# Weights, side input and output in transposed layout, quantisation on VectorE

### What is the reference?

```python
# per layer: decayed sums of exp(F)*F and of exp(F), forward and backward in time
num = nf + nb - ekv + euk * F
den = df + db - ek + euk
y = sigmoid(x) * (num / max(den, 1e-8)) * (0.8 + 0.2 * tf)      # tf = sigmoid(sum(cond))
# layer 0: x1 = x + top-1 of 8 experts (softmax gate), low rank A and Bw, times 4
# layer 1:
def absmean_quant(w):
    scale = mean(abs(w))
    return sign(w) * (abs(w) >= scale * 0.7)
h = gelu(y @ absmean_quant(w1).T + b1)
out = x1 + h @ absmean_quant(w2).T + b2
```

### What does the change do?

F, w1, w2 and the output get their layouts outside the device program: F arrives with channels on the partitions, w1 and w2 arrive transposed, and the output leaves with channels on the partitions. The conditions are repeated on all partitions within the small vectors' load. TensorE keeps the transposes of x. ScalarE makes one sign pass and keeps the absolute values; VectorE forms each quantised weight in four passes of 1,024 columns. VectorE adds bias and x1 to the last product on the way out of PSUM, where ScalarE made six plain copies and GpSimd added the bias before. The output scale moves from the values to the sigmoid and the mask. Three `h_high` go from VectorE to ScalarE.

```diff
-            act.dma_start(cond_rows[:, :], cond).then_inc(cond_loaded, 16)
             act.dma_start(vec[:, :], vectors).then_inc(vec_loaded, 16)
...
             def key_exp(b):
-                act.wait_ge(FT_psum, F_read(b))
-                act.activation(ek_raw[:, b], chunked(F_bank[b]), ACT.Exp).then_inc(ek_exp, 1)
+                act.wait_ge(F_loaded[b], 16)
+                act.activation(ek_raw[:, b], FT[:, b], ACT.Exp).then_inc(ek_exp, 1)
...
+            def signs(k):
+                act.wait_ge(w_loaded[k], 16)
+                act.activation(w_sign[:, k], w_nat[:, k], ACT.Sign).then_inc(w_sign_ready, 1)
...
-            result(act, 0)
             gelus(2, 0)
             act.preload_act_table_set("natural_log_exp_and_others")
             log_den(1, 3)
             reciprocal(1, 3)
-            result(act, 1)
             act.preload_act_table_set("gelu_and_others")
+            h_high(act, 2, 0)
             gelus(2, 1)
             h_high(act, 2, 1)
             gelus(2, 2)
             gelus(2, 3)
+            h_high(act, 2, 2)
             gelus(3, 0)
+            h_high(act, 3, 0)
...
+            def quantise(k, half):
                 dve.wait_ge(thr_ready, 1)
+                dve.wait_ge(w_sign_ready, k + 1)
...
+                dve.scalar_tensor_tensor(into, part[0], bank[DVE_BANK][:, THR_AT + k:THR_AT + k + 1], part[1],
+                                         ALU.is_ge, ALU.mult).then_inc(wT_ready[2 * k + half], 1)
...
+            clip_first_keys(dve, 0)
             forward_chunk(0, 0, DEN, 0)
+            output_scales()
...
             select_expert(1, 0)
+            quantise(0, 0)
...
             select_expert(2, 1)
+            quantise(0, 1)
...
             own_keys(1, 2)
+            quantise(1, 0)
...
             xin_high(dve, 1)
+            quantise(1, 1)
...
             backward(1, 3, DEN)
+            result(0, 0)
+            result(0, 1)
             backward(1, 3, NUM)
             add_den(1, 3)
             add_num(dve, 1, 3)
-            h_high(dve, 2, 0)
             times_tanh(dve, 3)
...
             h_low(dve, 2, 1)
-            h_high(dve, 2, 2)
             h_high(dve, 2, 3)
+            result(1, 0)
+            result(1, 1)
             h_low(dve, 2, 2)
-            h_high(dve, 3, 0)
...
-            last_result(dve, 0)
-            last_result(dve, 1)
+            result(2, 0)
+            result(2, 1)
+            result(3, 0)
+            result(3, 1)
...
+        def result(b, o):
...
+            nc.vector.scalar_tensor_tensor(outb[:, b % 2, o], o_region(b, o), bT[:, NF + o:NF + o + 1], x1T(b)[:, o],
+                                           ALU.add, ALU.add).then_inc(out_ready[b + o if last else b], 1)
```

More of the change, by code:

```diff
@@ L24, with adaln_ffn_kernel @@
 NUM_RING = 4
-def adaln_ffn_kernel(nc, x, fside, cond, vectors, At, Bt, w1, w2, out):
+def adaln_ffn_kernel(nc, x, fside, vectors, At, Bt, w1, w2, out):
     NB, T, C = x.shape
-    NE = (vectors.shape[1] - 18) // 2
+    NE = 8
     DFF = 4 * C
-    TD = cond.shape[1]
+    TD = (vectors.shape[1] - 34) // NB
     NC = C // P
@@ L62, in adaln_ffn_kernel @@
         ident = sb("ident", [P, P])
-        identb = sb("identb", [P, P], BF16)
         expert_of = sb("expert_of", [P, P])
         recip_bias = sb("recip_bias", [P, 1])
-        vec = sb("vec", [P, 2 * LAYERS * NC + NF + NC + NC * NE])
+        vec = sb("vec", [P, vectors.shape[1]])
         W_AT, U_AT, BIAS_AT, GATE_AT = 0, LAYERS * NC, 2 * LAYERS * NC, 2 * LAYERS * NC + NF + NC
+        COND_AT = GATE_AT + NC * NE
         bT = vec[:, BIAS_AT:GATE_AT]
         tf = sb("tf", [P, 3, NB])
+        cond_sum = sb("cond_sum", [P, NB])
         out_scale = sb("out_scale", [P, NB])
+        mask_scale = sb("mask_scale", [P, NB])
         edecay = sb("edecay", [P, LAYERS * NC])
@@ L213, in den_at, with o_region @@
             return chunked(den_bank[NB * l + b])
+        def o_region(b, o):
+            if b < NB - 1:
+                return bank[o_bank[b % 2]][:, o * T:(o + 1) * T]
+            return bank[LAST_BANK if o else o_bank[b % 2]][:, 0:T]
         def logits_at(b, n):
@@ L254, in add_one @@
             nc.gpsimd.wait_ge(tanh_ready, b + 1)
-            nc.gpsimd.tensor_scalar(sig[:, b], sig[:, b], 1.0, 1.0, ALU.mult, ALU.add).then_inc(one_added, 1)
+            nc.gpsimd.wait_ge(scale_ready, 1)
+            nc.gpsimd.tensor_scalar(sig[:, b], sig[:, b], out_scale[:, b:b + 1], out_scale[:, b:b + 1], ALU.mult, ALU.add).then_inc(one_added, 1)
         def times_tanh(eng, b):
@@ L313, in h_high @@
                 eng.wait_ge(hlo_ready[j], b)
-            if b == 0:
-                eng.wait_ge(qT_psum, 8)
-            elif b >= 2:
+            if b >= 2:
                 eng.wait_ge(o_psum[b - 2], j + 1)
             copy_on(eng, h_hi[:, b % 2, 2 * j:2 * j + 2], h32[:, b % 2, 2 * j:2 * j + 2]).then_inc(hhi_ready[j], 1)
-        def result(eng, b):
-            eng.wait_ge(o_psum[b], NJ)
-            if b >= 2:
[L323 to L330, removed]
+        def result(b, o):
+            last = b == NB - 1
+            if last:
+                nc.vector.wait_ge(o_last, o + 1)
+            else:
+                nc.vector.wait_ge(o_psum[b], NJ)
+            nc.vector.wait_ge(x1T_ready, b + 1)
+            nc.vector.wait_ge(vec_loaded, 16)
+            if b >= 2:
+                nc.vector.wait_ge(out_stored[b - 2], 16)
+            nc.vector.scalar_tensor_tensor(outb[:, b % 2, o], o_region(b, o), bT[:, NF + o:NF + o + 1], x1T(b)[:, o],
+                                           ALU.add, ALU.add).then_inc(out_ready[b + o if last else b], 1)
         block = ctx.enter_context(nc.Block())
@@ L358, in _ @@
             for b in range(NB - 1):
-                sp.wait_ge(out_ready[b], 1)
+                sp.wait_ge(out_ready[b], NC)
                 sp.dma_start(out_tiles[b], outb[:, b % 2]).then_inc(out_stored[b], 16)
-            for n in range(NT):
+            for o in range(NC):
                 b = NB - 1
-                sp.wait_ge(out_ready[b + n], 1)
-                sp.dma_start(out_tiles[b][:, n], outb[:, b % 2, n]).then_inc(out_stored[b + n], 16)
+                sp.wait_ge(out_ready[b + o], 1)
+                sp.dma_start(out_tiles[b][:, o], outb[:, b % 2, o]).then_inc(out_stored[b + o], 16)
             for k in range(NB + 1):
@@ L491, in cond_exp @@
             def cond_exp():
-                act.wait_ge(cond_psum, 1)
-                act.activation(tf[:, 1], bank[COND_BANK][:, 0:NB], ACT.Exp, scale=-1.0).then_inc(cond_exped, 1)
+                act.wait_ge(cond_ready, 1)
+                act.activation(tf[:, 1], cond_sum[:, :], ACT.Exp, scale=-1.0).then_inc(cond_exped, 1)
             def key_exp(b):
-                act.wait_ge(FT_psum, F_read(b))
-                act.activation(ek_raw[:, b], chunked(F_bank[b]), ACT.Exp).then_inc(ek_exp, 1)
+                act.wait_ge(F_loaded[b], 16)
+                act.activation(ek_raw[:, b], FT[:, b], ACT.Exp).then_inc(ek_exp, 1)
             def first_key_exp(c):
[L500 to L512, removed]
+                act.wait_ge(F_loaded[0], 16)
+                act.activation(ek_raw[:, 0, c], FT[:, 0, c], ACT.Exp).then_inc(ek_exp, 1)
             def log_den(l, b):
@@ L583, in gelus @@
                     act.wait_ge(hlo_ready[j], b - 1)
+                else:
+                    for half in range(2):
+                        act.wait_ge(wT_ready[2 * b + half], 1)
                 for f in (2 * j, 2 * j + 1):
@@ L609, in _ @@
             abs_sum(0)
+            reciprocal(0, 1)
             abs_sum(1)
-            reciprocal(0, 1)
             gate_exp(0)
-            sign_below(0)
-            sign_above(0)
+            signs(0)
             copy_mask(0)
-            evacuate_wT(0)
-            sign_above(1)
+            signs(1)
             log_den(0, 2)
@@ L712, in input_gates, with output_scales @@
                 dve.tensor_scalar(tf[:, 0], tf[:, 2], 0.5, 0.5, ALU.mult, ALU.add).then_inc(tf_ready, 1)
-                dve.tensor_scalar(out_scale[:, :], tf[:, 2], -0.2, -0.8, ALU.mult, ALU.add).then_inc(scale_ready, 1)
+            def output_scales():
+                dve.wait_ge(tf_ready, 2)
+                dve.tensor_scalar(out_scale[:, :], tf[:, 2], 0.2, 0.8, ALU.mult, ALU.add).then_inc(scale_ready, 1)
+                dve.tensor_scalar(mask_scale[:, :], tf[:, 2], 0.2 * EXTRA_SCALE, 0.8 * EXTRA_SCALE, ALU.mult, ALU.add).then_inc(scale_ready, 1)
+                dve.tensor_scalar(bank[DVE_BANK][:, NEG_AT:NEG_AT + NB], tf[:, 2], -0.2, -0.8, ALU.mult, ALU.add).then_inc(scale_ready, 1)
             def decays():
@@ L753, in forward_chunk @@
                 if q == DEN:
-                    dve.wait_ge(ek_ready[b], c + 1 if b == 0 else NC)
+                    if b == 0 and c == 0:
+                        dve.wait_ge(ek_first, 1)
+                    else:
+                        dve.wait_ge(ek_ready[b], NC)
                 else:
@@ L814, in refine_rec @@
                 dve.wait_ge(dr_ready[r], u + 1)
```

(121 more changed lines are left out.)

187 lines of the change are left out of this document (47 added, 140 removed).

### What does the profiler show before the change?

One profiled execution on the slowest core, in us unless ns is written; L12 is line 12 of the kernel. 1 busy time (PEld: TensorE's weight loads), 2 busy tenths in 40 slices (PEclk: granted clock), 3 DMA queues, 4 the chain that ended last, 5 costly groups with the idle time before them and its releaser, 6 DMA issues. The chain is left out here.

```text
span 100.3 us, 2076 instructions
## 1 busy us (share of the span) xinstructions
PE 90.5 (90%) x646; PEld 82.0 (82%) x646; DVE 86.4 (86%) x203; ACT 78.0 (78%) x138; POOL 66.3 (66%) x90
## 2 busy tenths in 40 slices
PE   3896899969989999999799999999899999899970
PEld 2694699958678888888688888889799999799960
DVE  3389999999999999999999999999999978892230
ACT  3579994998986589999667499997988799966420
POOL 4077779989983895078968987999981966005400
PEclk9999999999999999999999999999999999999997
DMA  0999995000000000000000000000000022000006
GB/s 21 323 351 371 422 410 208 0 3 0 3 0 0 0 3 7 0 0 0 0 3 7 0 0 0 0 0 0 0 0 7 32 72 102 2 0 10 0 0 209
DMA packets 4018, 6.43 MB, mean 64 GB/s; under 512 B 424, under 2 KB 3496, under 8 KB 3752
## 3 DMA queue, kind: packets, MB, share of 16 engines
q1 hardware_dynamic: 3856, 6.29, 17.1%
q10 hardware_dynamic: 152, 0.02, 0.1%
HBM read 5.26 MB, written 1.05 MB: 63 GB/s over the span
## 5 line engine op out<-in xcount | busy, mean ns | idle before, releaser
L294 POOL TENSOR_TENSOR h_lo<-h,h_hi 128x512 fp32r<-128x512 f32 x9 | 12.3, 1369 | 12.2 <-DVE h_hi L302 7.0
L763 DVE TENSOR_TENSOR_SCAN run<-bank,kv 128x256 f32<-128x256 f32 x32 | 19.9, 672 | 0.0
L1167 PE MATMUL bank<-xin_hi,w1T 128*128 128x256 f32 x64 | 16.2, 290 | 0.8 <-DVE xin_lo L288 0.4
L1201 PE MATMUL bank<-w2T,h_hi 128*128 128x256 f32 x64 | 16.1, 288 | 0.0
L1099 PE MATMUL bank<-num,AT 128*128 128x256 f32 x64 | 15.5, 385 | 0.5 <-DVE hm L869 0.5
L1167 PE MATMUL bank<-xin_lo,w1T 128*128 128x256 f32 x64 | 15.7, 282 | 0.0
L585 ACT ACTIVATE h<-bank,vec 128x256 f32<-128x256 f32 x32 | 13.3, 477 | 3.0 <-PE bank L1167 2.7
L1201 PE MATMUL bank<-w2T,h_lo 128*128 128x256 f32 x64 | 15.6, 282 | 0.0
L1115 PE MATMUL bank<-hm,BT 128*128 128x256 f32 x64 | 14.6, 382 | 0.1
L1167 PEld LDWEIGHTS bank<-xin_hi,w1T 128*128 128x128 f32 x64 | 12.1, 190 | 1.7 <-DVE xin_lo L288 0.6
L1115 PEld LDWEIGHTS bank<-hm,BT 128*128 128x128 f32 x64 | 11.9, 190 | 1.7 <-DVE hm L869 0.2
(11 more groups left out here) (129 smaller groups left out, 210.1 us busy)
## 6 DMA issues: line engine op xcount, KB each, us to landing
w_nat<-in_w_dram SPq DMA_DIRECT2D x2, 1024.0 KB, 9.0
F_nat<-in_fside_BxSxS_dram SPq DMA_DIRECT2D x4, 256.0 KB, 4.0
x_nat<-in_x_dram SPq DMA_DIRECT2D x4, 256.0 KB, 5.4
out_dram<-outb SPq DMA_DIRECT2D x3, 256.0 KB, 2.2
AT<-in_A_dram SPq DMA_DIRECT2D x1, 512.0 KB, 10.7
BT<-in_Bw_dram SPq DMA_DIRECT2D x1, 512.0 KB, 11.4
out_dram<-outb SPq DMA_DIRECT2D x2, 128.0 KB, 2.1
vec<-in_vectors_dram ACTq DMA_DIRECT2D x1, 17.0 KB, 3.2
```

The source lines that it names most:

```text
L294: eng.tensor_tensor(h_lo[:, b % 2, 2 * j:2 * j + 2], h32[:, b % 2, 2 * j:2 * j + 2], h_hi[:, b % 2, 2 * j:2 * j + 2].bitcast(F32), ALU.sub ...
L763: dve.tensor_tensor_scan(run[:, r, c, q], decay_ps[:, l, c, b:b + 1].broadcast_to([P, T]), kv[:, b, c, q], 0.0, ALU.mult, ALU.add).then_in ...
L1167: mm = pe.matmul(bank[g_bank[g]][:, (f % 2) * T:(f % 2 + 1) * T], w1T[:, c, f * P:(f + 1) * P], part[:, b % 2, c], start=(c == 0 and part ...
L1201: mm = pe.matmul(o_region(b, n), part[:, b % 2, f, n * P:(n + 1) * P], w2T[:, f], start=False, stop=(f == NF - 1 and part is h_lo and (n = ...
```

### How fast was the old version?

| | us |
|---|---|
| time, median of 3 | 102.22 |
| span of the profiled execution | 100.3 |
| VectorE busy, of the span | 86.4 (86%) |
| TensorE busy | 90.5 (90%) |
| ScalarE busy | 78.0 (78%) |
| GpSimd busy | 66.3 (66%) |
| first scan of VectorE starts at | 5.41 |
| 32 second-pass weight matmuls (L1140), busy | 4.4 |
| 16 transposes that place x1 in the output (L1193), busy | 2.4 |
| load of the small vectors, 17 KB, issue to landing | 3.2 |

### Faster or slower?

Slower: a run takes 8.0% more time than it did.

The changed kernel takes 110.46 us (four runs, 110.26 to 110.67) against 102.25 us before on the same chip: 1.080 times the time before, with a 95% interval of 1.0765 to 1.0841. The prediction said 107.0 us and a range of 104.4 to 108.6; the sign is right, the size is not. Ratios are of fast executions: two of the ten of the last experiment, of 104.06 and 104.61 us at a mean granted clock of 0.95, are slow and stay out of its ratio.

A forecast was written before the change was run, and what follows sets the result against it. The prediction took VectorE to bound the kernel from its first scan to the last xin_lo, followed by a fixed TensorE tail. Sum: 102.2 + 5.7 - 1.3 - 0.2 + 0.6 = 107.0 us, range 104.4 to 108.6.

The forecast's parts named there:

- VectorE bounds, TensorE's saving buys little: From first scan to last xin_lo VectorE sets the time; work leaving TensorE gains little, as TensorE waits for VectorE.
- Four passes, 4.8 us: VectorE's four quantising passes of 1,024 columns, all ahead of the last xin_lo, add 4.8 us to its list.
- Two results 0.9 us, one h_high less 0.42: On VectorE's list, two results of 256 columns add 0.9 us and one h_high of 0.42 us goes.
- The start may gain 0.2: At the start, 0.2 us may be gained since F needs no transpose, though the small vectors' load is larger.
- 0.4 for the first clip and the scales: On VectorE's list, the first clip and the scales add about 0.4 us.
- 1.3 us back: Between 82 and 88 us VectorE waits for ScalarE's reciprocal; a later denominator finds ScalarE free, giving 1.3 us back.
- Tail, 0.6 us for the `h_high` behind ScalarE's table load: In the tail, sequence 2's h_high stands behind ScalarE's table load, so the last product waits: about 0.6 us lost.

The follow-up runs named there:

- the last experiment: The changed kernel without the four quantising passes (threshold comparison left out), with the old start and one h_high back on VectorE: 102.72 us, ratio 1.0026.

### Why was the prediction right in sign and short by 3.5 us?

The main cause of the outcome is that the change put work on VectorE, and ahead of VectorE's first scan, when VectorE's list was already what set the end. Undoing three things together (the four quantising passes left out, the old small load and start, one `h_high`, the cast that makes the high part of the hidden layer's output, back on VectorE) brought the kernel to 1.0026 times the time before (0.9995 to 1.0057), with the transposes still gone from TensorE and the results still on VectorE. The passes are the largest part: leaving them out alone brought 110.46 us to 106.79 us, 1.0803 to 1.0453 of the time before.

- **VectorE bounds, TensorE's saving buys little: right.** VectorE's last `xin_lo`, the low part of the hidden layer's input, came 8.28 us later, and the whole span 8.6 us. With unread matmuls put on TensorE, busy 94.9 us instead of 90.0, the kernel took 109.89 us; at a mean granted clock of 0.98 it took 109.22 to 110.71 us and the kernel before 102.28 to 102.86. The row that the prediction named for TensorE waiting on VectorE shows only a wait of 0.2 us for ScalarE; after the change TensorE's gate matmuls do wait for VectorE, 5.8 us in three waits.
- **Four passes, 4.8 us: right.** The prediction drew the length of a 1,024-column pass, 1.15 to 1.25 us, from those of 256 and 512 columns. Each took 1.28 us, a little more, but the next instruction starts 1.20 us after it, and so the sum came out; the delays after one to four of them are 3.70, 4.90, 6.10 and 7.30 us.
- **Two results 0.9 us, one h_high less 0.42: right in size.** They measured 0.77 and 0.33.
- **"The start may gain 0.2", with 0.4 for the first clip and the scales: the step that failed most.** Together they made VectorE's list 0.2 us later; the first backward scan came 1.84 us later. The prediction looked at F, which does arrive ready, and put the larger vectors' load aside. But the sums of the conditions, which every decay needs, now come out of that load: it landed at 4.63 us, where a separate load of 1 KB let VectorE sum at 2.14 us before. From the sum on, the steps to the decays (an exponential, a reciprocal, the products) now follow the vectors' landing instead of running ahead of it, and the decays came 0.74 us later. The size of the load, 145 KB, matters less: the 17 KB load of before landed at about 4.5 us (issued at 1.34, 3.2 us to landing). The first clip, now on VectorE, held the first scan back by another 0.58 us, and the three scales the second scan by 0.2. The last 0.3 belongs to the second clip, which was on VectorE before: beside a multiplication of GpSimd it took 0.92 us instead of 0.40. With the old start put back alone the first backward scan stood at 9.62 us, 0.29 before the kernel before: in that execution the gain that the prediction expected of F was there.
- **"1.3 us back" from VectorE's wait for ScalarE: about 0.6.** Of the 1.37 us in which VectorE was not busy between 82 and 88 us, only 0.89 was that wait; another 0.30 stood behind the last `xin_lo`, where it could give nothing back. The wait for the last reciprocal went from 0.89 us to 0.55, and another 0.22 came back ahead of the xin_lo of sequence 2. ScalarE was not free earlier: its table load for that reciprocal stands behind gelus which waited 1.5 us for TensorE.
- **Tail, 0.6 us for the `h_high` behind ScalarE's table load: the right move, another price.** TensorE did make eight matmuls of the last product late, but its last hidden layer started 0.87 us after the last `xin_lo` had begun, and 0.75 before: 0.1 us. Another 0.3 came at the very end: TensorE's last matmul ends 8.36 us later, the last write to the output 8.64, because VectorE now writes four results there, where it had two copies and ScalarE one of both halves. The real price of the late `h_high` lay ahead of the tail: it put GpSimd's `h_lo` beside VectorE's last `xin_hi`, which took 1.35 us instead of 0.43. With that one `h_high` back on VectorE the cast took 0.43 us.
- **Not foreseen: 0.65 us at the gate of sequence 1**, where TensorE ran at a mean clock of 0.72 (24 to 30 us) and its result came late. That the clock is the cause of it was not shown apart; with 56 unread matmuls more on TensorE VectorE's wait there was as long, 0.42 us.

Added up in the profiled executions, whose spans differ by 8.6 us where the prediction's sum has 4.8: of the 3.8 us missed the start is 1.6, the waits that gave less back 0.7, the cast with the tail 0.7 and the gate of sequence 1 0.65.

VectorE's last `xin_hi` cast was held up by an instruction of another engine. It was in flight from 92.60, GpSimd's `h_lo` from 92.40 to 93.67, and the cast ended at 93.95, 0.28 us after `h_lo`. The Trainium skill, page "SBUF — State Buffer", section "Who interferes with whom", says that a VectorE cast in a two-port mode contends with GpSimd, and that the one which issues first has the ports for its whole instruction while the other fully blocks. The trace agrees: GpSimd's instruction came first and had 1.07 us to go when the cast began, the cast took 0.92 us longer than elsewhere, and it was short again when that instruction ran earlier. Which mode the cast ran in, the trace doesn't show.

What stays open is the size of each smaller part. The old start put back alone took 109.9 us and the one `h_high` alone 110.18 us, 1.0778 and 1.0759 of the time before with intervals that overlap the changed kernel's, although VectorE's list moved as expected (last xin_lo 2.1 us earlier; cast 0.92 us shorter). The profiled executions show TensorE at 1.2 GHz taking the gain back, 1.5 us in the tail in one and a wait of 1.10 us in the other; whether every execution did so isn't shown. So the three parts together are shown to be the loss, and what each gave alone (3.5% of the time before, and two that can't be told from none) doesn't add to 8%.

### What carries over to other kernels?

Before taking work off an engine, look whether the list that sets the end gets shorter: here TensorE and ScalarE lost work and VectorE, which hardly waited, got 4.8 us more. When several inputs are packed into one load, ask which small one the first chain of work waits for; the sums of the conditions began 2.5 us later because they rode in a load that landed at 4.63 us. And a move of one instruction between two engines that had room can still hurt by what it sets beside what: price the neighbours' overlap, not only the instruction.

### What did the runs show of the hardware that was not expected?

- The collision goes the other way too, when VectorE comes first. GpSimd's multiplication of own values took 2.27 us at 63.45, beside a quantising pass that had begun at 63.29, where its fastest took 1.27; its xin_lo took 2.26 us at 72.52, beside a pass from 72.36.
- A TensorE wait of 2.19 us ahead of the tail was followed by a clock of 1.00 in the changed kernel and of 0.50 (90 to 92 us) in the kernel without the passes. In the latter the last hidden layer's first 16 matmuls took 3.25 us, and 2.08 when 18 identity matmuls stood in the wait.
- The landing of the 145 KB load, and with it VectorE's start, moved between executions: VectorE's sum out of it began at 4.08 to 4.74 us in the five profiles that have it, and the first scan at 6.18 to 6.85.
